# Three projection banks and two job banks in PSUM, the octet's first exponential behind the tap, earlier subtractions on GpSimd

### Which function is being tuned?

```python
proj = einsum('bld,ed->ble', u, W_in)              # 256 + 2 * 32 * 64 channels, z, A_log
conv = conv_b + sum(xp[:, w:w + L, :] * conv_w[:, w] for w in range(4))
x, Bm, Cm = split(silu(conv))                      # 32 heads, state 64, head width 8
A_cumsum = cumsum(-softplus(A_log)); L = exp(_segsum(A))     # chunks of 128 tokens
Y_diag = einsum('bclhn,bcshn,bhcls,bcshp->bclhp', C, B, L, X)
states = einsum('bclhn,bhcl,bclhp->bchpn', B, decay_states, X)
Y_off  = einsum('bclhn,bchpn,bhcl->bclhp', C, states, exp(A_cumsum))
y = (Y_diag + Y_off + D * X) * silu(z); out = rmsnorm(y) @ W_out.T
```

### What was edited?

One bank goes from the small jobs to the projections: three banks take the tiles in turn, counted over all passes, and a projection waits for the last tap of the tile three before it instead of two. The jobs take two banks in turn and wait for the job two before. ScalarE runs all the slot's early exponentials behind the slot's tap, also in the first slot of an octet. GpSimd runs the subtractions of heads 2 to 7 of an octet two slots ahead of their exponential (one before), and within a slot all subtractions stand ahead of the masks. The input's normalization on GpSimd goes over slots 28, 29 and 30 in place of 28 and 29.

```diff
--- before.py
+++ after.py
@@ -189,7 +189,7 @@
     ve2, rstd2 = sb("f_ve2", [P, NBC]), sb("f_rstd2", [P, NBC])
 
     p_up, p_dn = home["p_up"], home["p_dn"]
-    p_x, p_gt = home["p_t"][0:2]
+    p_x, p_gt = home["p_t"]
 
     f_small, f_bu, f_wgt = sem("f_small"), sem("f_bu"), sem("f_wgt")
     f_bias = sem("f_bias")
@@ -629,10 +629,10 @@
         mhalf = sb("mhalf", [P, NBC])
 
 
-        p_proj = [ps("p_proj0"), ps("p_proj1")]
+        p_proj = [ps("p_proj0"), ps("p_proj1"), ps("p_proj2")]
         p_g = [ps("p_g0"), ps("p_g1")]
         p_y = ps("p_y")
-        p_t = [ps("p_t0"), ps("p_t1"), ps("p_t2")]
+        p_t = [ps("p_t0"), ps("p_t1")]
 
 
         s_mats, s_const, s_wo = sem("s_mats"), sem("s_const"), sem("s_wo")
@@ -688,7 +688,7 @@
 
         def bank(name, i):
             ahead = jobs_before(i)
-            return (ahead + place(name, i)) % len(p_t)
+            return (ahead + place(name, i)) % 2
 
         def jobs_of(i):
             return TAIL_JOBS if i == PAIRS else JOBS[i == 0]
@@ -708,13 +708,11 @@
 
         def wait_bank(eng, name, i):
 
-            k = place(name, i) - len(p_t)
-            if k >= 0:
-                wait_taken(eng, jobs_of(i)[k], i)
-            elif i != 0:
-                wait_taken(eng, jobs_of(i - 1)[k], i - 1)
-            elif JOBS_AHEAD + k >= 0:
-                eng.wait_ge(s_tdone["dve"], JOBS_AHEAD + k + 1)
+            k = place(name, i)
+            if k >= 2:
+                wait_taken(eng, jobs_of(i)[k - 2], i)
+            else:
+                eng.wait_ge(s_tdone["dve"], taken_before("dve", i) + (k - 1))
 
         def flat(t):
             return t[:].rearrange("p a b -> p (a b)")
@@ -749,7 +747,7 @@
 
         def exp_heads(n, i):
 
-            return exp_heads(0, i + 1) if n == SLOTS else last_heads(n, i) + early_heads(n, i)
+            return exp_heads(n - SLOTS, i + 1) if n >= SLOTS else last_heads(n, i) + early_heads(n, i)
 
         def quad_at(n, i):
 
@@ -767,6 +765,10 @@
                 return None, None, None, None
             return (i - 1 if tag else i), q, v, tag
 
+        def proj_bank(i, m):
+
+            return p_proj[(i * TILES + m) % len(p_proj)]
+
         def tile_of(n):
 
             return n % (2 * QT)
@@ -792,8 +794,8 @@
             return bc_flat[:, at:at + half].rearrange("p (a b) -> p a b", a=EXPERTS * (KT if name == "up" else FT))
 
         home = {"w_hi": w_hi, "w_lo": w_lo, "xh_hi": xh_hi, "xh_lo": xh_lo, "x_in": u_in, "ident": ident, "mhalf": mhalf,
-                "bc": bc, "xT": xT, "b_tok": b_tok, "x_pad": x_pad, "p_up": p_proj,
-                "p_dn": [[p_g[0], p_g[1]], [p_t[2], p_y]], "p_t": p_t}
+                "bc": bc, "xT": xT, "b_tok": b_tok, "x_pad": x_pad, "p_up": p_proj[0:2],
+                "p_dn": [[p_g[0], p_g[1]], [p_proj[2], p_y]], "p_t": p_t}
         on_sync, on_tensor, on_scalar, on_gpsimd, on_vector = expert_programs(nc, sb, sem, home, x1_dram, b_up, b_down, w_gate, out)
 
         block = ctx.enter_context(nc.Block())
@@ -927,15 +929,15 @@
 
             def project(i, m):
 
-                if not (i == 0 and m < 2):
-                    pe.wait_ge(s_tap0, i * TILES + m - 1)
+                if i * TILES + m >= len(p_proj):
+                    pe.wait_ge(s_tap0, i * TILES + m + 1 - len(p_proj))
                 if i == 0 and m in (0, TILES // 2):
                     pe.wait_ge(s_wsplit, 4 if m else 2)
                 for k in range(KT):
                     if m == 0:
                         pe.wait_ge(s_tdone["dve"], taken_before("dve", i) + k + 1 - KT)
                     cols = slice(m * P, (m + 1) * P)
-                    r = split3(p_proj[m % 2][:], w_hi[:, k, cols], w_lo[:, k, cols], xh_hi[:, k], xh_lo[:, k], k, k == KT - 1)
+                    r = split3(proj_bank(i, m)[:], w_hi[:, k, cols], w_lo[:, k, cols], xh_hi[:, k], xh_lo[:, k], k, k == KT - 1)
                 r.then_inc(s_proj, 1)
 
             def project_za(i, c):
@@ -1205,7 +1207,7 @@
                         act.wait_ge(s_xd, i * 2)
                     dst = xT[:, m // 2]
                 act.wait_ge(s_proj, i * TILES + m + 1)
-                nc.scalar.activation(dst, p_proj[m % 2][:], ACT.Identity, bias=cb[:, m:m + 1],
+                nc.scalar.activation(dst, proj_bank(i, m)[:], ACT.Identity, bias=cb[:, m:m + 1],
                                      scale=cw[:, m, TAPS - 1:TAPS]).then_inc(s_tap3, 1)
 
             def silu_pairs(i, q, h):
@@ -1303,7 +1305,7 @@
             def one_pass(i):
                 first = i == 0
                 for n in range(SLOTS):
-                    for head in last_heads(n, i) + (early_heads(n, i) if n % QH == 0 else []):
+                    for head in last_heads(n, i):
                         decays(*head)
                     if n == 3:
                         softplus(i)
@@ -1319,7 +1321,7 @@
                     if n < XT:
                         newest_tap(i, 2 * n)
                     newest_tap(i, seq(n), n)
-                    for head in early_heads(n, i) if n % QH else []:
+                    for head in early_heads(n, i):
                         decays(*head)
                     if n % QT in (1, 2):
                         q, h = (n // QT - 1) % QUADS, n % QT - 1
@@ -1372,7 +1374,10 @@
             pool.memset(x_dec[:], 0.0).then_inc(s_init, 1)
             pool.wait_ge(s_init, 4)
 
-            def decay_exponents(i, g):
+            def decay_view(g):
+                return decay[:, g % NL].rearrange("p (c l) -> p c l", c=NBC)
+
+            def exponent(i, g):
 
                 if g % 2 == 0:
                     piece = i * PIECES + g // 2
@@ -1381,21 +1386,25 @@
                     pool.wait_ge(s_cstok, i + 1)
                 if not (i == 0 and g < NL):
                     pool.wait_ge(s_y, i * NQUAD + g // QUAD - 1)
-                v = decay[:, g % NL].rearrange("p (c l) -> p c l", c=NBC)
                 row = cs_rows[:, (i * PIECES + g // 2) % RING, g % 2].rearrange("p (c l) -> p c l", c=NBC)
-                pool.tensor_tensor(v, row, cs_tok[:, i % 2, :, g].unsqueeze(2).broadcast_to([P, NBC, P]),
+                pool.tensor_tensor(decay_view(g), row, cs_tok[:, i % 2, :, g].unsqueeze(2).broadcast_to([P, NBC, P]),
                                    ALU.subtract).then_inc(s_sub, 1)
+
+            def causal(i, g):
                 pool.wait_ge(s_sub, i * SLOTS + g + 1)
                 pool.sem_inc(s_held, 1)
-                pool.affine_select(out=v, in_=v, compare_op=ALU.is_ge, fill=-1e30, base=0,
+                pool.affine_select(out=decay_view(g), in_=decay_view(g), compare_op=ALU.is_ge, fill=-1e30, base=0,
                                    pattern=[[0, NBC], [1, P]], channel_multiplier=-1).then_inc(s_mask, 1)
 
             def exponents_at(n, i):
 
                 now = [head for head in exp_heads(n, i) if head[1] % QH == 0]
-                soon = [head for head in exp_heads(n + 1, i) if head[1] % QH]
+                soon = [head for head in exp_heads(n + 1, i) if head[1] % QH == 1]
+                soon += [head for head in exp_heads(n + 2, i) if head[1] % QH > 1]
                 for head in now + soon:
-                    decay_exponents(*head)
+                    exponent(*head)
+                for head in now + soon:
+                    causal(*head)
 
             def pow_of(out, src, done, ready, value, i):
                 pool.wait_ge(ready, value)
@@ -1473,8 +1482,8 @@
                             add_residual(i - 1)
                     if n == 27:
                         pow_of(rstd[:], ve[:], s_lnpow, s_ln, i * 13 + 22, i)
-                    if n in (28, 29):
-                        norm_apply(i + 1, i, (0, 1) if n == 28 else (2, 3))
+                    if n in (28, 29, 30):
+                        norm_apply(i + 1, i, {28: (0,), 29: (1,), 30: (2, 3)}[n])
 
             pow_of(rstd[:], ve[:], s_lnpow, s_ln, 9, 0)
             for i in range(PAIRS):
@@ -1613,7 +1622,7 @@
                 n = {1: 0, 3: 1}.get(m, m - XT)
                 dst = xT[:, m // 2] if m in (0, 2) else bc[:, tile_of(n)]
                 d3 = dst.rearrange("p (b t) -> p b t", b=2)
-                src = p_proj[m % 2][:].rearrange("p (b t) -> p b t", b=2)
+                src = proj_bank(i, m)[:].rearrange("p (b t) -> p b t", b=2)
                 before, done = {2: (s_tap3, s_tap2), 1: (s_tap2, s_tap1), 0: (s_tap1, s_tap0)}[w]
                 dve.wait_ge(before, i * TILES + m + 1)
                 nc.vector.scalar_tensor_tensor(out=d3[:, :, shift:], in0=src[:, :, :SEQ - shift], scalar=cw[:, m, w:w + 1],
```

### What did one profiled run look like?

One profiled execution on the slowest core, in us unless ns is written; L12 is line 12 of the kernel. 1 busy time (PEld: TensorE's weight loads), 2 busy tenths in 40 slices (PEclk: granted clock), 3 DMA queues, 4 the chain that ended last, 5 costly groups with the idle time before them and its releaser, 6 DMA issues.

```text
span 1260.2 us, 24759 instructions
## 1 busy us (share of the span) xinstructions
PE 1071.9 (85%) x9264; PEld 841.8 (67%) x9264; DVE 1020.0 (81%) x1889; ACT 784.0 (62%) x1166; POOL 743.0 (59%) x800
## 2 busy tenths in 40 slices
PE   3798889888888888888888888888888789999996
PEld 3566666666666666666666666666666568899995
DVE  7888889888988898789878988889888754776564
ACT  3576676666666666667667666666676662554452
POOL 1167446754685559455936593659365826667765
PEclk9899999999999999899999999999999888999998
DMA  5222123222321332123212221223222431113111
GB/s 206 78 85 68 68 87 109 68 68 95 117 68 54 104 108 80 55 95 102 85 51 96 100 84 62 101 85 104 72 86 70 137 91 35 50 51 89 62 35 50
DMA packets 53415, 104.29 MB, mean 83 GB/s; under 512 B 4656, under 2 KB 35760, under 8 KB 52784
## 3 DMA queue, kind: packets, MB, share of 16 engines
q1 hardware_dynamic: 53296, 102.71, 24.4%
HBM read 93.78 MB, written 8.91 MB: 81 GB/s over the span
## 4 chain that ended last, share of the span: by engine, by line
PE 29%; ACT 23%; POOL 20%; DVE 14%; issue 10%; DMA 2%; POOLq 0%; SPq 0%; ACTq 0%; DVEq 0%
PE p_proj L913 7%; POOL decay L1386 7%; ACT bc L1217 6%; PE p_proj L269 6%; DVE bc L1619 6%; ACT bc L1208 5%; POOL decay L1390 4%; PE p_g L269 3%; POOL u_norm L1446 3%; PE p_g L990 3%; ACT L1217 2%; ACT L1244 2%; PE p_t L269 2%; POOL u_norm L1455 2%; ACT b_tok L1247 2%
## 5 line engine op out<-in xcount | busy, mean ns | idle before, releaser
L1619 DVE SCALAR_TENSOR_TENSOR bc<-p_proj,cw,bc 128x510 f32<-128x510 f32 (+2 forms) x768 | 561.0, 740 | 120.4 <-ACT bc L1208 113.8
L1386 POOL TENSOR_TENSOR decay<-cs_rows,cs_tok 128x512 f32<-128x512 f32 x256 | 269.7, 1054 | 208.8 <-PE p_y L1006 165.0
L1208 ACT ACTIVATE bc<-p_proj,cb,cw 128x512 f32<-128x512 f32 x256 | 197.5, 771 | 157.9 <-PE p_proj L913 157.9
L913 PE MATMUL p_proj<-xh_hi,w_hi 128*128 128x512 f32 x544 | 244.0, 449 | 59.2 <-DVE bc L1619 42.5
L1244 ACT ACTIVATE decay<-decay 128x512 f32<-128x512 f32 x256 | 158.8, 627 | 146.5 <-POOL decay L1390 144.9
L913 PE MATMUL p_proj<-xh_hi,w_lo 128*128 128x512 f32 x544 | 217.6, 400 | 0.0
L913 PE MATMUL p_proj<-xh_lo,w_hi 128*128 128x512 f32 x544 | 217.4, 400 | 0.0
L1390 POOL TENSOR_SCALAR_AFFINE_SELECT decay<-decay 128x512 f32<-128x512 f32 x256 | 164.5, 642 | 59.6 <-POOL decay L1386 59.6
L1625 DVE TENSOR_TENSOR decay<-p_g,decay 128x512 f32<-128x512 f32 x256 | 174.2, 681 | 12.9 <-PE p_g L990 12.8
L913 PEld LDWEIGHTS p_proj<-xh_hi,w_hi 128*128 128x128 f32 x544 | 103.7, 191 | 121.0 <-DVE bc L1619 69.7
L990 PEld LDWEIGHTS p_g<-bc 64*128 64x128 f32 x2048 | 128.4, 191 | 79.1 <-issue 78.8
(11 more groups left out here) (168 smaller groups left out, 2042.1 us busy)
## 6 DMA issues: line engine op xcount, KB each, us to landing
cs_rows<-sums SPq DMA_DIRECT2D x128, 512.0 KB, 3.7
bc<-w_tiles SPq DMA_DIRECT2D x4, 1088.0 KB, 8.5
x_in<-u SPq DMA_DIRECT2D x8, 512.0 KB, 5.2
z_raw<-u SPq DMA_DIRECT2D x8, 512.0 KB, 4.0
x_dram<-u_norm SPq DMA_DIRECT2D x8, 512.0 KB, 3.3
x_in<-x_dram SPq DMA_DIRECT2D x8, 512.0 KB, 4.3
bc<-x_dram SPq DMA_DIRECT2D x8, 512.0 KB, 4.9
out<-bc SPq DMA_DIRECT2D x7, 512.0 KB, 3.2
```

Of the source, the lines that this page charges most:

```text
L913: r = nc.tensor.matmul(out, x, y, start=(k == 0 and m == 0), stop=(last and m == 2))
L1208: nc.scalar.activation(dst, p_proj[m % 2][:], ACT.Identity, bias=cb[:, m:m + 1], scale=cw[:, m, TAPS - 1:TAPS]).then_inc(s_tap3, 1)
L1386: pool.tensor_tensor(v, row, cs_tok[:, i % 2, :, g].unsqueeze(2).broadcast_to([P, NBC, P]), ALU.subtract).then_inc(s_sub, 1)
L1619: nc.vector.scalar_tensor_tensor(out=d3[:, :, shift:], in0=src[:, :, :SEQ - shift], scalar=cw[:, m, w:w + 1], in1=d3[:, :, shift:], op0=AL ...
```

### How long did it take before?

| | |
|---|---|
| time, median of 3 (lowest, highest) | 1264.39 us (1260.36, 1264.71) |
| profiled execution, its own time | 1262.04 us |
| its span | 1260.2 us |
| granted TensorE clock, mean | 0.976 of full speed |
| busy PE, PEld | 1071.9 us (85%), 841.8 us (67%) |
| busy DVE | 1020.0 us (81%) |
| busy ACT | 784.0 us (62%) |
| busy POOL | 743.0 us (59%) |
| chain that ended last | PE 29%, ACT 23%, POOL 20%, DVE 14%, issue 10% |

### What was predicted before the run?

No engine alone was taken as the bound, but a ring of TensorE's projection, ScalarE's tap and VectorE's freeing of the bank. Sum: 1264 - 25 - 12 + 8 + 2 = 1237 us, range 1212 to 1262 us.

### What happened to the run time?

The edit cost 1.1% of the run time.

The changed kernel took 1276.86 us (median of 4, 1274.85 to 1278.74), the kernel before 1263.97 us (median of 4, 1260.36 to 1264.71). The ratio is 1.0107, 95% interval 1.0083 to 1.0132: slower by 12.9 us. The profiled execution took 1274.85 us.

The account below looks back on a forecast made before the run.

Parts of the forecast that it names:

- later first masks: On GpSimd, subtracting all heads before masking costs the first mask a microsecond at times: plus 2 us.
- A third bank lets TensorE project one tile further ahead; I count about 25 us of TensorE's waits as gone: State-space block's projections: a third bank removes about 25 us of TensorE's waits for a free bank over eight passes.
- Some 12 us more off the ring: At octet starts, ScalarE's tap ahead of the exponential and earlier GpSimd subtractions save some 12 us beyond the bank's gain.
- The plus of 8 us for two job banks: Small jobs on in-order TensorE: waiting for the job two before also holds the next projection, 1 us a pass, 8 us.
- its strongest rival: ZA and cumulative-sum jobs hold TensorE 3 us or more a pass; about 1275 us; slower by over 0.5% had chance 0.10.
- A small misreading: The prediction took its rows of waits to cover some seven passes of 118 us.

### Why was the prediction wrong?

The forecast was 1237 us, faster by 27 us, from three changes: a third PSUM bank for the projections (minus 25 us), ScalarE's tap ahead of the octet's first exponential with GpSimd's subtractions earlier (minus 12 us), and fewer banks for the small jobs with later first masks (plus 10 us). The kernel took 1276.86 us against 1263.97 us.

**The main cause was in no term of the sum: the input's normalization moved later.** The diff also spreads the normalization of the next pass's input on GpSimd over slots 28, 29 and 30 in place of 28 and 29. The prediction gives this line no wait and no cost, and no reason for leaving it out. That is the step that failed first. In the kernel before, the last blocks of this normalization ended 1.8 us ahead of TensorE's transposes of them; the later places delay them by 3.8 us. Now TensorE waits 2.0 to 2.8 us for them at seven passes' ends, and VectorE waits behind the transposes. With that one line put back the changed kernel took 1260.18 us, 16.7 us less; in the kernel before, that line alone cost 12.8 us. GpSimd was busy for only 59% of the span, but that average hides this stretch: in the pass read closely, from the normalization of the previous pass's output (478.29 us) to the last block (497.10 us) it never paused for longer than 0.23 us, so whatever is put ahead of that block there delays it.

**"A third bank lets TensorE project one tile further ahead; I count about 25 us of TensorE's waits as gone" was the wrong step on the rest.** The waits for a projection bank did go (39 us from 130 to 960 us, in the rows for `bc` and `xT`, to none). But TensorE runs in its program order, and the next thing that it does in the slot, the scores, waits for a mix of VectorE that stands behind the same tap of ScalarE. So the wait moved to the scores: with the banks alone (three for projections, two for jobs, nothing else changed), from 22.6 to 49.4 us. The total of TensorE's waits hardly moved (118 and 113 us), but short ones joined to long ones: of 2 us or more there were 7, and now 25, the longest 3.3 us. Behind such waits the granted clock was often low, and over the whole execution the same matmuls kept TensorE busy 16.6 us longer (1088.5 us for 1071.9). The banks alone took 1282.18 us, 19.4 us more than the kernel before. With the ScalarE and GpSimd parts beside them the banks made no difference clear of the runs' spread: 1260.18 us with and 1258.22 us without them, the normalization at its old place in both, and 1276.86 us with and 1275.87 us without, at its new one. The sum had put minus 17 us on them, minus 25 and plus 8.

**"Some 12 us more off the ring" (the loop of projection, tap and freed bank) had the right direction and about twice the size.** ScalarE's order and GpSimd's earlier subtractions alone, with the normalization at its old place, took 1258.22 us, 6.4 us less than the kernel before (ratio 0.9948, 0.993 to 0.9966). ScalarE's wait for GpSimd's masks fell from 118.0 to 16.8 us, but its wait for projections grew from 129.3 to 220.8 us: ScalarE was relieved of a wait and met the next one. Beside the third bank the same two parts gave 22.0 us (1282.18 to 1260.18 us), most of which only made up for what the bank cost.

**The plus of 8 us for two job banks stays unproved as a size.** Waits of this kind are in the trace of the banks alone (13.4 us at the z and A_log jobs, 9.4 us at the transposes of x, from 130 to 960 us; neither row was in the kernel before), but other job waits fell, and no run parted them from the third projection bank. As its strongest rival the prediction named 1275 us, by these job banks. The measured 1276.86 us is close to that, but it came from the late normalization, so the nearness is luck. A small misreading stands beside it: a pass takes 123 us and not 118, so 130 to 960 us are 6.7 passes.

**The clock had no term.** Of the 14.4 us between the profiled spans of the changed kernel and of the one with the normalization put back, TensorE's waits are 8.9 us (181.6 us for 172.7) and its longer busy time with the same matmuls 5.7 us (1077.9 us for 1072.2). So the late normalization cost more than the waits themselves. But the mean granted clock by itself does not tell the loss: with the normalization put back it was 0.961, almost as low as the 0.959 of the changed kernel, and TensorE's busy time was within 0.3 us of that of the kernel before, whose clock was 0.976. The Trainium skill, in "TensorE: Matmul & The Clock Gate", section "Why this matters for your kernels", advises against long idle gaps between bursts of matmuls, since the clock drops to its lower level behind them. The trace agrees behind the wait of 3.24 us with the banks alone (0.50 over the next 6.2 us); behind 2.01 us, shorter than the gaps that the page warns of, the clock was low too (0.64 over 4.7 us), and there the measurement decides.

### What carries over to other kernels?

Read every line of a diff for the one consumer that waits for it, and look up the slack ahead of that consumer before calling the line a detail: here one moved slot on an engine that was busy 59% of the time cost more than the rest of the change brought (16.7 us against 2.6 us). Before counting a removed wait as gain, ask what the same in-order engine waits for next; if both waits hang on the same producer, as here, a spare buffer can just move the wait. And look at how long the single waits of the matmul engine are, not only at their sum: here 25 waits of 2 us or more in place of 7 went with 16.6 us more of busy time, though the sum of the waits hardly moved.

### What did the runs show of the hardware?

Nearly the same total of TensorE's waits went with different speeds. Around waits of 1.38 and 1.47 us, 1.6 us apart, the kernel before was granted 1.00 of the clock; behind a single wait of 3.24 us the kernel with the third bank alone ran 6.2 us at 0.50. Behind 2.01 us the clock was 0.64 over the next 4.7 us.

It doesn't follow every time. Counted over the 4 us behind each wait of 2 us or more from 130 to 960 us, the clock was under 0.95 behind 3 of 7 in the kernel before (all seven are the same wait of 3.0 us, once a pass, for `b_tok`), behind 18 of 25 with the banks alone, and behind 13 of 13 in the changed kernel with the normalization put back. So which waits bring a low clock can't be told from their length alone in these runs. Nor does a low clock always cost time: this last kernel was 2.6 us faster than the kernel before the change.
